# Delta rule: diagonal blocks inverted for one iteration at a time, decays made from spread rows, the order of TensorE's scan changed

## The chip, the cores and the metric

One core of one Trainium2 chip. The metric is the device time of one execution in microseconds; the median of three runs of the kernel before is 4147.08 us (4146.72 to 4147.59). Engines: TensorE (PE), VectorE (DVE), ScalarE (ACT), GpSimd (POOL), and SyncE (SP), which here only issues DMA transfers.

## What is computed

Two layers on x (4 sequences of 512 tokens, 256 channels), each with a layer norm, a mixer and a feed-forward part. The change is in the first mixer, a gated delta rule with 16 key heads and two value heads to each, head size 128:

```python
def step(S, inp):
    q_t, k_t, v_t, b_t, d_t = inp
    Sk = jnp.einsum('bhi,bhipj->bhpj', k_t, S)
    dv = b_t[..., None] * (v_t - Sk)
    upd = jnp.einsum('bhi,bhpj->bhipj', k_t, dv)
    S = S * d_t[:, :, None, :, None] + upd
    o = jnp.einsum('bhi,bhipj->bhpj', q_t, S)
    return (S, o)
```

q, k and v come from a projection and a causal convolution of four taps; q and k are normalised; d = exp(-softplus(a) exp(A_log)). The output is scaled by its root mean square, gated with silu(z) and projected back to 256 channels. Behind it come a feed-forward part with spline weights, an attention and a quantised feed-forward part, which the change does not touch.

## The kernel before, in words

The delta rule works in chunks of 128 tokens. One iteration is one key head (hk, 0 to 15) and one sequence (b, 0 to 3): 64 iterations, the first 60 in a hardware loop over hk with four bodies, the last four written out. An iteration has 4 chunks x 2 value heads = 8 units (U), in two groups of four. For each unit a lower triangular 128x128 matrix I - Nt has to be inverted, with Nt[t, s] = -beta k_t k_s exp(decay from s to t); a similar matrix attT gives the outputs within the chunk. Then the scan runs over the four chunks: times_state (k and q times the state S, 568 and 570), right_side on VectorE (1066), solve (576), scale_u (1074), update (582, and 1084 on VectorE), output (589).

**Look-ahead.** While iteration it scans, its body also prepares the keys of iteration it+3 (AHEAD = 3): projection (442), copy and taps, squares and norms, decays, products (475) and the triangles Nt and attT (996). It also prepares the values of it+1 (project_vz, 454).

**Decays.** GpSimd's spread_gates (870) multiplies the logarithms of the gates with a triangle into gm (128x1024). TensorE's decays (465, 466) sums gm over tokens in fp32 and adds a mask in bf16, into a PSUM bank, once for each group; ScalarE (exp_decays, 735) takes the exponential of a bank into E.

**Block inverses.** The four 32x32 diagonal blocks of Nt of each unit are inverted by substitution on GpSimd, the rest by products on TensorE (levels). The blocks travel through DRAM. blocks_out (373) writes those of an iteration in four transfers of 32 KB. pair_in (381, 382) reads those of two iterations: dg, one whole block on each of 64 partitions, twice, and W, each second row of a block. GpSimd's substitute (896, 899) then does 60 dependent operations and adds the diagonal (904). inverses_out (389) writes W in two transfers, and inverses_in (396) reads the inverses into XTa for each of the two iterations in four transfers of 32 KB. A substitution for a pair is split: steps 1 to 12 at the end of the even body, 13 to 30 within the odd one.

**GpSimd's order in a body:** scale_outputs (881, 883: the root mean square, and O of the iteration before scaled), wo times a half at b = 1 (925), spread_gates, substitution (part 2, odd b), root_norms (876), substitution (part 1, even b). TensorE needs the scaled O for turn_outputs (491), which stands about a third into its own body, with the halves of the output projection (498) later in the scan.

**SP's order in a body:** wkq at b = 0; at odd b the inverses out and in; blocks out; at even b the pair in; at b = 2 wo_raw (430) and wvz (432). A wait in SP's queue holds up all that is behind it.

**First stage.** The gates of all 64 iterations are computed at once (first_norm_and_gates); before the loop a prologue prepares the keys of iterations 0 to 2 and the substitution of the first pair.

Of the kernel before, what the change touches and what calls it, by code (L numbers as in the profile page):

```python
# [31 lines left out]
NB = P // BLK  # L32
ITERS = NK * B
# [81 lines left out]
def first_norm_and_gates(nc, sem, banks, keep, ins):  # L115
# [3 lines left out]
    with ExitStack() as ctx:  # L119
        def sb(n, shape, dt=FP32):  # L120
# [10 lines left out]
                 (keep["normw"][:], ins["norm_w"]), (dtb[:], ins["dt_bias"].partition_broadcast(P)),  # L131
# [45 lines left out]
        def _(pe):  # L177
# [9 lines left out]
            for n, w in enumerate((BEFORE, UPTO, AFTER, ALL)):  # L187
                nc.tensor.matmul(banks[4 + n][:], tri[:, w, :], lg[:], start=True, stop=True).then_inc(pe_step, 1)

        @block.vector  # L190
        def _(dve):
# [3 lines left out]
            for n, dst in enumerate((nb, na)):  # L195
                for k in range(2):
# [19 lines left out]
            nc.vector.tensor_copy(quantity(G_LOG), flat(lg[:]))  # L216

            nc.vector.tensor_copy(keep["eye_b"][:], ident[:])
            nc.vector.tensor_scalar(keep["negmask"][:].rearrange("p (u t) -> p u t", u=GU), tri[:, AFTER, :].unsqueeze(1).broadcast_to((P, GU, P)),
                                    -30000.0, None, ALU.mult)  # L220
# [6 lines left out]
            dve.wait_ge(act_step, 9)  # L227
            nc.vector.tensor_scalar(quantity(G_NPREV), quantity(G_NPREV), -1.0, None, ALU.mult)


def delta_rule(nc, sem, banks, keep, ins):
# [9 lines left out]
    tri, negmask, eye_b, ones1 = (keep[k] for k in ("tri", "negmask", "eye_b", "ones1"))  # L241
    with ExitStack() as ctx:
# [25 lines left out]
        W = sb("W", [P, BLK // 2, BLK])  # L268
        tmp = sb("tmp", [P, BLK // 2 * BLK // 2])
        halfw = sb("halfw", [P, 1])  # L270
        ones2 = sb("ones2", [P, 2])
# [22 lines left out]
        EB, AB = banks[2], [banks[3], banks[2]]  # L294
# [11 lines left out]
        e_ready, e_stored, a_ready = s_("e_ready"), s_("e_stored"), s_("a_ready")  # L306
        lt_stored, att_stored = s_("lt_stored"), s_("att_stored")
        lt_written, sub_loaded, sub_step, sub_done, w_written = (s_(n) for n in ("lt_written", "sub_loaded", "sub_step", "sub_done", "w_written"))
# [14 lines left out]
        INITS = 15  # L323
        NORMS = 5
        AHEAD = 3
        STEPS_A = 12
# [39 lines left out]
        def _(sp):  # L366
            def blocks_out(h, b):

                j = number(h, b)
                sp.wait_ge(lt_stored, j * 2 + 2)  # L370
                for n in range(NB):
                    here = slice(n * BLK, (n + 1) * BLK)
                    sp.dma_start(ins["lt_blocks"][b // 2, b % 2, :, n].rearrange("u r c -> r u c"), Nt[b][here, :, here]).then_inc(lt_written, 16)

            def pair_in(h, b):

                sp.wait_ge(lt_written, (number(h, b) + 1) * 16 * NB)
                pair = ins["lt_blocks"][b // 2]
                for half in range(2):
                    rows = slice(half * HALF, (half + 1) * HALF)  # L380
                    sp.dma_start(dg[rows], pair.rearrange("i u n r c -> (i u n) r c")).then_inc(sub_loaded, 16)
                    sp.dma_start(W[rows], pair.rearrange("i u n (m two) c -> two (i u n) m c", two=2)[half]).then_inc(sub_loaded, 16)

            def inverses_out(h, b):

                sp.wait_ge(sub_done, h * 2 + b // 2 + 1)
                for half in range(2):
                    rows = slice(half * HALF, (half + 1) * HALF)
                    sp.dma_start(ins["xt_blocks"][b // 2].rearrange("i u n (m two) c -> two (i u n) m c", two=2)[half], W[rows]).then_inc(w_written, 16)
                sp.wait_ge(w_written, (h * 2 + b // 2 + 1) * 32)  # L390

            def inverses_in(b):

                for n in range(NB):
                    here = slice(n * BLK, (n + 1) * BLK)
                    sp.dma_start(XTa[b % 2][here, :, here], ins["xt_blocks"][b // 2, b % 2, :, n].rearrange("u r c -> r u c")).then_inc(xta_loaded[b % 2], 16)
# [6 lines left out]
            pair_in(0, 1)  # L403
            blocks_out(0, 2)
            inverses_out(0, 1)
            sp.wait_ge(inits, INITS)
            inverses_in(0)
            inverses_in(1)

            def body(hk, b, final):  # L410
                it = number(hk, b)
                keys = keys_of(hk, b, final)
                if b == 0 and not final:
                    sp.wait_ge(kq_proj, (it + AHEAD + 1) * 2)
                    sp.dma_start(wkq[:], ins["w_kq"][bass.ds(hk + 1, 1)].rearrange("a p h n -> p (a h) n")).then_inc(kq_loaded, 16)
                if b % 2:
                    following = values_of(hk, b, final)
                    if following is not None:
                        inverses_out(*after(*following, 1))
                        sp.wait_ge(x12_ready, it * 2)  # L420
                        inverses_in(following[1])
                        sp.wait_ge(x12_ready, it * 2 + 2)
                        inverses_in(following[1] + 1)
                if keys is not None:
                    blocks_out(*keys)
                    if b % 2 == 0:
                        pair_in(*keys)
# [8 lines left out]
        def _(pe):  # L436
# [21 lines left out]
            def decays(h, b, g):  # L458

                j = number(h, b)  # L460
                if g == 0:
# [1507 lines left out]
```

## Time and profile before

| | |
|---|---|
| Median of three runs | 4147.08 us |
| The profiled execution | 4150.46 us, span 4148.6 us |
| TensorE busy | 3803.0 us, 92% of the span |
| VectorE, ScalarE, GpSimd busy | 2035.0, 1446.3, 1178.2 us |
| Mean granted clock | 0.864 of full |
| Delta rule, start-up included | from 55 to about 2780 us |

Busy times are sums over the whole span. A matmul's time in a row runs from its start to its modelled end, and matmuls overlap, so what one costs is read from the distance of starts. A wait is put down to what came last.

### The profile page before, as it was taken

To read this page: it belongs to the slowest core of one execution; us is meant where nothing else is said; L and a number is where in the kernel's file an instruction comes from. 1 tells how busy PE (TensorE), PEld (TensorE's weight loads), DVE (VectorE), ACT (ScalarE), POOL (GpSimd) and SP (SyncE) were. 2 spreads that over 40 slices of the span, in tenths; PEclk is the share of its full clock that TensorE was granted. 3 is DMA by queue.
4 is the path that set the end of the run, shared out by engine and by line. 5 is a ranking of instruction groups with operands and counts; after the bars stand their busy time and mean duration, and the time that the engine had idled before them with its cause. 6 is when DMAs were issued, how large, how long until landed. Compare 5 with 4: busy or idle time off the path is not lost. (4 is left out here: it accounts for less than half of the span.)

```text
span 4148.6 us, 59631 instructions
## 1 busy us (share of the span) xinstructions
PE 3803.0 (92%) x18944; PEld 2468.4 (59%) x18944; DVE 2035.0 (49%) x5252; ACT 1446.3 (35%) x3943; POOL 1178.2 (28%) x2311
## 2 busy tenths in 40 slices
PE   6799999999999999999999999974989999999989
PEld 4567676766676767766767676752544444444335
DVE  4465656565656565656565656546133232323111
ACT  2344444444444444444444444432101222122221
POOL 1443354334443543443435433510030000000000
PEclk8899999999999999999999999986976565665579
DMA  1111111111111111101011111001010000000000
GB/s 46 19 30 19 35 24 25 27 32 19 30 19 35 24 25 27 33 19 30 19 35 24 25 27 32 16 18 40 0 47 7 1 5 3 4 4 1 1 0 20
DMA packets 297348, 88.00 MB, mean 21 GB/s; under 512 B 276849, under 2 KB 282481, under 8 KB 297073
## 3 DMA queue, kind: packets, MB, share of 16 engines
q1 hardware_dynamic: 296064, 83.78, 9.5%
q8 instruction: 172, 2.82, 0.3%
q14 instruction: 104, 0.84, 0.1%
q10 hardware_dynamic: 1008, 0.56, 0.0%
HBM read 62.52 MB, written 18.87 MB: 20 GB/s over the span
## 5 line engine op out<-in xcount | busy, mean ns | idle before, releaser
L896 POOL TENSOR_TENSOR gd_tmp<-gd_W,gd_dg 128x30 f32<-128x30 f32 (+7 forms) x960 | 330.5, 344 | 660.6 <-DMA gd_W<-lt_blocks 590.3
L454 PE MATMUL bank<-xnT,gd_wvz 128*128 128x512 f32 x1024 | 482.9, 594 | 1.7 <-DVE gd_cvv L941 1.7
L1768 DVE TENSOR_REDUCE at_mx<-bank 128x1 f32<-128x512 f32 (+3 forms) x352 | 209.6, 637 | 492.6 <-PE bank L1572 492.6
L1670 ACT ACTIVATE at_prob<-bank 128x512 f32<-128x512 f32 x320 | 176.2, 595 | 547.6 <-PE bank L1582 273.9
L899 POOL TENSOR_TENSOR gd_W<-gd_W,gd_tmp 128x30 f32<-128x30 f32 (+7 forms) x960 | 344.0, 358 | 75.2
L1565 PE MATMUL bank<-at_k,at_q 8*128 8x512 f32 (+3 forms) x1024 | 353.1, 682 | 8.7 <-DMA at_q<-at_flat 8.7
L941 DVE SCALAR_TENSOR_TENSOR gd_cvv<-bank,gd_cw,gd_cvv 128x511 f32<-128x511 f32 (+2 forms) x384 | 284.4, 741 | 118.2 <-ACT gd_cvv L724 115.8
L1582 PE MATMUL bank<-at_q,at_k 9*128 9x512 f32 x640 | 320.7, 937 | 3.0 <-ACT at_prob L1670 2.9
L941 DVE SCALAR_TENSOR_TENSOR gd_kq<-bank,gd_cw,gd_kq 128x511 f32<-128x511 f32 (+2 forms) x384 | 286.0, 746 | 39.1 <-ACT gd_kq L719 30.3
L454 PEld LDWEIGHTS bank<-xnT,gd_wvz 128*128 128x128 f32 x1024 | 180.6, 191 | 130.4 <-issue 123.7
L442 PE MATMUL bank<-xnT,gd_wkq 128*128 128x512 f32 x512 | 247.9, 609 | 4.8 <-DVE gd_ones L1035 4.8
L498 PE MATMUL bank<-gd_wo,gd_gated 128*128 128x256 f32 x1040 | 249.5, 383 | 1.7 <-DVE x L1024 0.9
L793 ACT ACTIVATE gd_qss<-bank,gd_gt 128x128 f32<-128x128 f32 x384 | 120.2, 364 | 374.8 <-PE bank L570 374.8
L1565 PEld LDWEIGHTS bank<-at_k,at_q 8*128 8x128 f32 x1024 | 162.2, 264 | 138.9 <-DVE at_mx L1768 68.3
L881 POOL TENSOR_TENSOR gd_rms<-gd_ms,gd_halves 128x8 f32<-128x8 f32 x65 | 106.8, 1643 | 468.5 <-DVE gd_ms L1012 468.5
L498 PEld LDWEIGHTS bank<-gd_wo,gd_gated 128*128 128x128 f32 x1040 | 194.7, 192 | 26.9 <-issue 1.6
L491 PE MATMUL bank<-ident,gd_O 128*128 128x128 f32 x520 | 103.8, 336 | 92.9 <-POOL gd_O L883 92.9
L589 PEld LDWEIGHTS bank<-gd_uh,gd_attT 128*128 128x128 f32 x1024 | 158.3, 195 | 42.8 <-issue 30.1
L1074 DVE TENSOR_SCALAR gd_us<-bank,gd_cr 128x128 f32<-128x128 f32 x384 | 116.2, 344 | 133.1 <-PE bank L576 133.1
L876 POOL TENSOR_TENSOR gd_nk<-gd_n,gd_halves 128x4 f32<-128x4 f32 x64 | 64.9, 1014 | 391.0 <-DVE gd_n L972 391.0
L728 ACT ACTIVATE gd_zt<-bank 128x512 f32<-128x512 f32 x128 | 76.5, 597 | 281.5 <-PE bank L454 281.5
L788 ACT ACTIVATE gd_uh<-bank 128x256 f32<-128x256 f32 x256 | 98.5, 385 | 205.3 <-DVE gd_us L1074 143.5
(192 smaller groups left out, 7366.5 us busy)
## 6 DMA issues: line engine op xcount, KB each, us to landing
gd_dg<-lt_blocks SPq DMA_DIRECT2D x64, 256.0 KB, 3.9
gd_wvz<-in_w_vz SPq DMA_DIRECT2D x16, 512.0 KB, 4.3
lt_blocks<-gd_Nt SPq DMA_DIRECT2D x256, 32.0 KB, 1.6
gd_W<-lt_blocks SPq DMA_DIRECT2D x64, 128.0 KB, 3.9
xt_blocks<-gd_W SPq DMA_DIRECT2D x64, 128.0 KB, 2.5
gd_XTa<-xt_blocks SPq DMA_DIRECT2D x256, 32.0 KB, 1.9
spl_basis<-in_spl_basis SPq DMA_DIRECT2D x16, 320.0 KB, 2.9
gd_wkq<-in_w_kq SPq DMA_DIRECT2D x16, 256.0 KB, 2.6
```

What stands on the lines that cost most here:

```text
L442: last = nc.tensor.matmul(PJ[n][:], wkq[:, c, n * D:(n + 1) * D], xnT[:, c, b * T:(b + 1) * T], start=(c == 0), stop=(c == CK - 1))
L454: last = nc.tensor.matmul(PJ[m % 2][:], wvz[:, c, m * D:(m + 1) * D], xnT[:, c, b * T:(b + 1) * T], start=(c == 0), stop=(c == CK - 1))
L498: last = nc.tensor.matmul(YB[:, (n % 2) * C:(n % 2 + 1) * C], gated[:, e, n * P:(n + 1) * P], wo[:, e * C:(e + 1) * C], start=(e == 0), st ...
L589: last = nc.tensor.matmul(QO[:, HH * D + e * D:HH * D + (e + 1) * D], A[:, HH * n + e, :], uh[:, e, :], start=True, stop=True)
L793: last = nc.scalar.activation(qss[:, e, :], QO[:, e * D:(e + 1) * D], ACT.Copy, scale=gt[b][:, G_INCL, HH * n + e:HH * n + e + 1])
L896: nc.gpsimd.tensor_tensor(part, W[:, 0:rows, s:s + 1].broadcast_to((P, rows, cols)), dg[:, s:s + 1, s + 1:].broadcast_to((P, rows, cols)), ...
L899: nc.gpsimd.tensor_tensor(W[:, 0:rows, s + 1:], W[:, 0:rows, s + 1:], part, ALU.add).then_inc(sub_step, 1)
L941: return nc.vector.scalar_tensor_tensor(dst[:, s:], bank[:, 0:T - s], cw[b][:, n, k:k + 1], dst[:, s:], ALU.mult, ALU.add)
L1565: nc.tensor.matmul(SC[n % 3][:, k * keys:(k + 1) * keys], q9[b % 2][32 * th:32 * th + HD, t_, g, i * P:(i + 1) * P], k9[b % 2][32 * th:32 ...
L1582: last = nc.tensor.matmul(PT[n % 2][:].rearrange("p (g t) -> p g t", g=GRP), k9[b % 2][32 * th:32 * th + QK, t_, c * P:(c + 1) * P], q9[b ...
L1670: nc.scalar.activation(prob[:, n % (2 * TH), :], PT[n % 2][:], ACT.Exp, scale=SCALE).then_inc(p_ready, 1)
L1768: nc.vector.tensor_reduce(mx[:, u % 2, h:h + heads], SC[n % 3][:, 0:heads * keys].rearrange("p (g n) -> p g n", g=heads), AX.X, ALU.max).t ...
```

## The change

- The substitution works on one iteration at a time. dg holds each block on four partitions (32 blocks x 4), and each of the four has each fourth row in W, so W is 8 rows of 32 for a partition. W starts from the identity (eye4, a new input) instead of from the loaded rows, so only dg is loaded (four transfers of 128 KB an iteration); there are 31 steps instead of 30, and no addition of the diagonal. The inverses of it+2 are made in body it, in one piece, after the mask and ahead of the norms.
- The decays: the first stage takes the running sums of the logarithms within a chunk, turns them with TensorE and writes them as rows to DRAM (decay_rows). In each body SP spreads the row of iteration it+3 over all partitions into gm (512 KB), GpSimd adds a mask (0 or -1e38) to it, and ScalarE takes exp(gm + bias) for each of eight units, the bias being the negative running sum. TensorE's decays go.
- TensorE's order in the scan: products of the first group ahead of update 0; the first value projection ahead of solution 1; products of the second group between solution 1 and update 1; the first output projection in two halves, ahead of times_state(2) and behind solution 2.

```diff
+def inverse_of(hk, b, final):
+    return None if final and b + 2 >= B else after(hk, b, 2)
 # SP
+def blocks_in(h, b):
+    sp.wait_ge(lt_written, (number(h, b) + 1) * 16 * NB)
+    for k in range(QUARTERS):
+        sp.dma_start(dg[k * BLK:(k + 1) * BLK], ins["lt_blocks"][b % 2].rearrange("u n r c -> (u n) r c")).then_inc(dg_loaded, 16)
 def inverses_out(h, b):
-    sp.wait_ge(sub_done, h * 2 + b // 2 + 1)
+    j = number(h, b)
+    sp.wait_ge(sub_done, j + 1)
+    for k in range(QUARTERS):
+        sp.dma_start(ins["xt_blocks"][b % 2].rearrange("u n (m four) c -> four (u n) m c", four=QUARTERS)[k],
+                     W[k * BLK:(k + 1) * BLK]).then_inc(w_written, 16)
+    sp.wait_ge(w_written, (j + 1) * 16 * QUARTERS)
+def decay_rows(h, b):
+    j = number(h, b)
+    if not isinstance(j, int) or j > 0:
+        sp.wait_ge(e_stored, j * 2)
+    sp.dma_start(gm[:].rearrange("p u t -> p (u t)"), ins["decay_rows"][bass.ds(j, 1)].rearrange("a n -> (a n)").partition_broadcast(P)).then_inc(rows_loaded, 16)
 # SP, before the loop
+decay_rows(0, 0)
 ...
+decay_rows(0, 1)
 blocks_out(0, 0)
+blocks_in(0, 0)
+decay_rows(0, 2)
 blocks_out(0, 1)
 sp.wait_ge(inits, INITS)
+inverses_out(0, 0)
+inverses_in(0)
+blocks_in(0, 1)
 blocks_out(0, 2)
 inverses_out(0, 1)
 inverses_in(1)
+blocks_in(0, 2)
 # SP, body
+    if keys is not None:
+        decay_rows(*keys)
     if b == 0 and not final:
         ...
+    inverse = inverse_of(hk, b, final)
+    if inverse is not None:
+        inverses_out(*inverse)
+        sp.wait_ge(x12_ready, it * 2 + 2)
+        inverses_in(inverse[1])
     if keys is not None:
         blocks_out(*keys)
+        blocks_in(*keys)
 # TensorE, body
     solve(0)
     pe.wait_ge(v_stored, it * 2 + 2)
     turn_outputs(it, 1)
-    if keys is not None:
-        pe.wait_ge(t2_stored[1], it * 2 + 2)
-        decays(*keys, 0)
+    pe.wait_ge(x12_stored[1], it + 1)
+    if keys is not None:
+        products(*keys, 0)
     pe.wait_ge(gated_ready, it * 2 + 1)
     update(0)
     output(0)
-    pe.wait_ge(x12_stored[1], it + 1)
-    if keys is not None:
-        products(*keys, 0)
     pe.wait_ge(gated_ready, it * 2 + 2)
     if keys is not None:
         sum_squares(*keys)
     times_state(1)
-    if keys is not None:
-        decays(*keys, 1)
-    solve(1)
     if values is not None:
         project_values(0)
+    solve(1)
+    if keys is not None:
+        products(*keys, 1)
     update(1)
     output(1)
-    if keys is not None:
-        products(*keys, 1)
+    project_chunk(0)
     times_state(2)
     if values is not None:
         project_values(1)
     solve(2)
-    project_outputs(it, 0)
+    project_chunk(1)
     update(2)
 # ScalarE
 def exp_decays(h, b, g):
-    act.wait_ge(e_ready, j * 2 + g + 1)
+    act.wait_ge(gm_ready, j + 1)
-    nc.scalar.activation(group(E, g)[:, :, 1:], units(EB[:]), ACT.Exp).then_inc(e_stored, 1)
+    for u in range(GU * g, GU * (g + 1)):
+        last = nc.scalar.activation(E[:, u, 1:], gm[:, u, :], ACT.Exp, bias=gt[b][:, G_LOG, u:u + 1])
+    last.then_inc(e_stored, 1)
 # GpSimd
+def mask_decays(h, b):
+    j = number(h, b)
+    pool.wait_ge(rows_loaded, j * 16 + 16)
+    nc.gpsimd.tensor_tensor(gm[:], gm[:], lowmask[:].unsqueeze(1).broadcast_to((P, U, P)), ALU.add).then_inc(gm_ready, 1)
+def substitute(h, b):
+    j = number(h, b)
+    step = j * SUB_STEPS
+    if not isinstance(j, int) or j > 0:
+        pool.wait_ge(w_written, j * 16 * QUARTERS)
+    nc.gpsimd.tensor_tensor(W[:], eye4[:], eye4[:], ALU.mult).then_inc(sub_step, 1)
+    for s in range(BLK - 1):
+        rows, cols = s // QUARTERS + 1, BLK - 1 - s
+        part = tmp[:, 0:rows * cols].rearrange("p (m c) -> p m c", c=cols)
+        if s == 0:
+            pool.wait_ge(dg_loaded, j * 16 * QUARTERS + 16 * QUARTERS)
+        pool.wait_ge(sub_step, step + 2 * s + 1)
+        nc.gpsimd.tensor_tensor(part, W[:, 0:rows, s:s + 1].broadcast_to((P, rows, cols)),
+                                dg[:, s:s + 1, s + 1:].broadcast_to((P, rows, cols)), ALU.mult).then_inc(sub_step, 1)
+        pool.wait_ge(sub_step, step + 2 * s + 2)
+        last = nc.gpsimd.tensor_tensor(W[:, 0:rows, s + 1:], W[:, 0:rows, s + 1:], part, ALU.add)
+        last.then_inc(sub_step if s < BLK - 2 else sub_done, 1)
 # GpSimd, before the loop
+for b in range(2):
+    substitute(0, b)
 # GpSimd, body
     scale_outputs(it)
     ...
     if keys is not None:
+        mask_decays(*keys)
+    if inverse_of(hk, b, final) is not None:
+        substitute(*inverse_of(hk, b, final))
     if keys is not None:
         root_norms(*keys)
 # first stage
+# VectorE, behind the gates' last exponential
+nc.vector.tensor_copy(na[:], banks[5][:]).then_inc(dve_step, 1)
+nc.vector.tensor_scalar(quantity(G_LOG), flat(banks[5][:]), -1.0, None, ALU.mult)
 nc.vector.tensor_scalar(quantity(G_NPREV), quantity(G_NPREV), -1.0, None, ALU.mult)
+dve.wait_ge(pe_step, 6)
+nc.vector.tensor_copy(mx[:], banks[0][:]).then_inc(dve_step, 1)
+# TensorE: four transposes of na into banks[0]
+# SP
+sp.wait_ge(dve_step, 8)
+sp.dma_start(ins["decay_rows"].rearrange("(n i) (u t) -> (i u) n t", n=N // P, u=U), mx[:].rearrange("p (n t) -> p n t", t=P)).then_inc(keep["rows_written"], 16)
+sp.wait_ge(keep["rows_written"], 16)
```

## Rows read from the trace of the kernel before

**Rows 1.** Stretches: busy us (instructions) by engine, PEclk, DMA share, GB/s.
```profile
100.00:2770.00 2670.00, 2479.39 (x14505) 1847.80 (x14505) 1580.15 (x4166) 1152.48 (x3384) 1101.77 (x2251) 0.96 0.13 26
...
1028.00:1034.00 6.00, 6.00 (x23) 4.37 (x23) 1.99 (x4) 1.88 (x4) 5.43 (x10) 0.50 0.01 3
```

**Rows 2.** Timeline of ScalarE, one copy of each iteration (start us, duration us, ...).
```profile
150.16 0.59 ACT L818 ACTIVATE gd_ktok<-bank 128x512 f32<-128x512 f32 x1
...
1061.47 0.59 ACT L818 ACTIVATE gd_ktok<-bank 128x512 f32<-128x512 f32 x1
...
1099.78 0.59 ACT L818 ACTIVATE gd_ktok<-bank 128x512 f32<-128x512 f32 x1
...
2638.94 0.59 ACT L818 ACTIVATE gd_ktok<-bank 128x512 f32<-128x512 f32 x1
```

**Rows 3.** Timeline of iteration 21 at the scaled O, and who waited for L883.
```profile
1025.37 1.90 POOL L883 TENSOR_TENSOR gd_O<-gd_O,gd_rms 128x1024 f32<-128x1024 f32 x1
...
1027.41 0.68 PE L491 MATMUL bank<-ident,gd_O 128*128 128x128 f32 x4 [3.04 <-POOL gd_O L883]
...
  PE bank L491: 92.9, 31
```

**Rows 4.** Timeline of iteration 22, the scan's first links.
```profile
1069.53 0.65 PE L555 MATMUL bank<-gd_XTb,gd_T 64*64 64x64 f32 x8 [0.53 <-issue]
...
1071.09 1.02 PE L465 MATMUL bank<-gd_gm,tri 128*128 128x512 f32 x2
...
1072.16 0.59 PE L582 MATMUL bank<-gd_us,gd_ktok 128*128 128x256 f32 x2
...
1076.76 0.63 ACT L793 ACTIVATE gd_qss<-bank,gd_gt 128x128 f32<-128x128 f32 x2 [3.13 <-PE bank L570]
...
1082.03 0.70 PE L568 MATMUL bank<-gd_S,gd_kq 128*128 128x256 f32 x2 [0.34 <-DVE gd_S L1084]
```

**Rows 5.** Timeline of GpSimd in a substitution.
```profile
1032.05 0.41 POOL L896 TENSOR_TENSOR gd_tmp<-gd_W,gd_dg 128x128 f32<-128x128 f32 x1
1032.54 0.46 POOL L899 TENSOR_TENSOR gd_W<-gd_W,gd_tmp 128x128 f32<-128x128 f32 x1
...
1045.33 0.22 POOL L896 TENSOR_TENSOR gd_tmp<-gd_W,gd_dg 128x15 f32<-128x15 f32 x1
1045.62 0.23 POOL L899 TENSOR_TENSOR gd_W<-gd_W,gd_tmp 128x15 f32<-128x15 f32 x1
```

**Rows 6.** Timeline of SP, which issues the transfers.
```profile
715.31 1.25 SPq L389 DMA_DIRECT2D xt_blocks<-gd_W  x2
...
718.61 3.77 SPq L396 DMA_DIRECT2D gd_XTa<-xt_blocks  x8
...
755.70 1.78 SPq L373 DMA_DIRECT2D lt_blocks<-gd_Nt  x4
...
758.69 0.49 SPq L381 DMA_DIRECT2D gd_dg<-lt_blocks  x1
759.24 0.59 SPq L382 DMA_DIRECT2D gd_W<-lt_blocks  x1
...
761.30 0.59 SPq L430 DMA_DIRECT2D gd_wo_raw<-in_w_out  x1
```

**Rows 7.** DMA issues: count, KB each, median us from issue to landing.
```profile
gd_wvz<-in_w_vz SPq DMA_DIRECT2D x16, 512.0 KB, 4.3
...
lt_blocks<-gd_Nt SPq DMA_DIRECT2D x256, 32.0 KB, 1.6
...
x<-in_x SPq DMA_DIRECT2D x4, 512.0 KB, 6.7
```

**Rows 8.** Timeline around the first iteration.
```profile
110.11 0.24 POOL L896 TENSOR_TENSOR gd_tmp<-gd_W,gd_dg 128x30 f32<-128x30 f32 x1
...
142.89 1.11 PE L602 MATMUL bank<-ident,gd_XTa 128*128 128x128 f32 x4 [21.86 <-DMA gd_XTa<-xt_blocks]
...
157.04 0.66 PE L491 MATMUL bank<-ident,gd_O 128*128 128x128 f32 x4
```

More of the change, by code:

```diff
@@ L32 @@
 NB = P // BLK
+QUARTERS = P // (U * NB)
 ITERS = NK * B
@@ L188, in _ @@
                 nc.tensor.matmul(banks[4 + n][:], tri[:, w, :], lg[:], start=True, stop=True).then_inc(pe_step, 1)
+            pe.wait_ge(dve_step, 7)
+            for n in range(N // P):
+                last = nc.tensor.transpose(banks[0][:, n * P:(n + 1) * P], na[:, n * P:(n + 1) * P], ident[:])
+            last.then_inc(pe_step, 1)
         @block.vector
@@ L456, in project_vz @@
                 last.then_inc(vz_proj, 1)
-            def decays(h, b, g):
-                j = number(h, b)
-                if g == 0:
-                    pe.wait_ge(gm_ready, j + 1)
-                else:
-                    pe.wait_ge(e_stored, j * 2 + 1)
-                nc.tensor.matmul(EB[:], tri[:, AFTER, :], group(gm, g).rearrange("p u t -> p (u t)"), start=True, stop=False)
-                nc.tensor.matmul(EB[:], eye_b[:], negmask[:], start=False, stop=True).then_inc(e_ready, 1)
             def products(h, b, g):
@@ L496, in project_outputs, with project_chunk @@
                 for n in (2 * k, 2 * k + 1):
-                    for e in range(HH):
-                        last = nc.tensor.matmul(YB[:, (n % 2) * C:(n % 2 + 1) * C], gated[:, e, n * P:(n + 1) * P],
-                                                wo[:, e * C:(e + 1) * C], start=(e == 0), stop=(e == HH - 1))
-                last.then_inc(y_ready, 1)
+                    project_chunk(n)
+            def project_chunk(n):
+                for e in range(HH):
+                    last = nc.tensor.matmul(YB[:, (n % 2) * C:(n % 2 + 1) * C], gated[:, e, n * P:(n + 1) * P],
+                                            wo[:, e * C:(e + 1) * C], start=(e == 0), stop=(e == HH - 1))
+                if n % 2:
+                    last.then_inc(y_ready, 1)
             pe.wait_ge(inits, INITS)
@@ L672, in body @@
                 if keys is not None:
-                    products(*keys, 1)
+                    pe.wait_ge(norms, j * NORMS + 1)
+                if b:
+                    pe.wait_ge(wo_ready, hk + 1)
+                project_chunk(0)
                 times_state(2)
@@ L883, in scale_outputs @@
                 nc.gpsimd.tensor_tensor(O[:], O[:], rms[:].unsqueeze(2).broadcast_to((P, U, D)), ALU.mult).then_inc(o_scaled, 1)
-            def substitute(pair, steps):
-                last = BLK - 2
-                for s in steps:
-                    rows, cols = (s + 1) // 2, BLK - 1 - s
-                    before = pair * (2 * last) + 2 * (s - 1)
+            def substitute(h, b):
[6 more added lines that the diff above has]
+                    rows, cols = s // QUARTERS + 1, BLK - 1 - s
@@ L891, in substitute @@
                     part = tmp[:, 0:rows * cols].rearrange("p (m c) -> p m c", c=cols)
-                    if s == 1:
-                        pool.wait_ge(sub_loaded, pair * 64 + 64)
-                    else:
-                        pool.wait_ge(sub_step, before)
+                    if s == 0:
+                        pool.wait_ge(dg_loaded, j * 16 * QUARTERS + 16 * QUARTERS)
+                    pool.wait_ge(sub_step, step + 2 * s + 1)
                     nc.gpsimd.tensor_tensor(part, W[:, 0:rows, s:s + 1].broadcast_to((P, rows, cols)),
@@ L897, in substitute @@
                                             dg[:, s:s + 1, s + 1:].broadcast_to((P, rows, cols)), ALU.mult).then_inc(sub_step, 1)
-                    pool.wait_ge(sub_step, before + 1)
-                    nc.gpsimd.tensor_tensor(W[:, 0:rows, s + 1:], W[:, 0:rows, s + 1:], part, ALU.add).then_inc(sub_step, 1)
-                if last in steps:
-                    pool.wait_ge(sub_step, pair * (2 * last) + 2 * last)
-                    for half in range(2):
-                        diagonal = W[:].rearrange("p m c -> p (m c)")[:, half::BLK + 2]
-                        last_one = nc.gpsimd.tensor_tensor(diagonal, diagonal, ones2[:, half:half + 1].broadcast_to((P, BLK // 2)), ALU.add)
-                    last_one.then_inc(sub_done, 1)
+                    pool.wait_ge(sub_step, step + 2 * s + 2)
```

87 lines of the change are left out of this document (21 added, 66 removed).

## The prediction

> **What bounds the kernel now.** I began with the table of stretches. In the delta rule (100 to 2770 us) TensorE is busy 2479 of 2670 us [rows 1], and an iteration has no room for anything else to set the pace, except in one place. The times at which the same instruction comes back in each iteration [rows 2] show two kinds: the pair shown is 38.31 us apart, and between iteration 0 and iteration 60 the mean is (2638.94 - 150.16) / 60 = 41.48 us, so every second one takes 44.65. The timeline there [rows 3] shows why: GpSimd, which has done the first half of the pair's substitution ahead of the scaling of O, ends that scaling only at 1027.3; TensorE stood idle for 3.04 us at its turn of O. 31 such waits cost 92.9 us by the view of the line. After it the granted clock is 0.50 (the 1.2 GHz level) for 6 us [rows 1], and the rest of the 6.3 us comes from there: 2.5 us of wait (3.04 less the 0.53 that the other kind of iteration idles near there too [rows 4]) and 3.8 us of clock. So TensorE bounds 38.3 us, and GpSimd's order costs 3.2 us per iteration on the average.
>
> **TensorE's part of the change.** A group of decays (two passes fp32, one bf16) starts at 1071.09 and the next instruction at 1072.16 [rows 4]: 1.07 us, two groups, **-2.14 us** per iteration. They also covered links of the scan. Right side 1 and its solution now have a projection between them (four passes of 512 columns, longer than a group of decays), so that link is covered. Between solution 1 and update 1 stand products instead of that projection, which just cover the scaling on VectorE. The third link ends in the wait of 0.34 us at 1082.03 [rows 4]; what VectorE does ahead of the state's update (a tap that waits for ScalarE's copy of the values, behind the solution's copy) is now later against TensorE, and half of the output projection (0.87 us) takes the place of the products. I put +0.2 there, and +0.3 for the update after solution 2, which half a projection covers where a whole one did. TensorE alone: 38.3 - 2.1 + 0.5 = **36.7 us**. ScalarE takes eight exponentials of 128x128 for two of 128x512; at the 0.63 us for two of its scaled copies of that size [rows 4] a group is 1.2 us instead of 0.60, beside TensorE's products and sums of squares: nothing on the path, 0.6 us if that cover went.
>
> **GpSimd's part.** The substitution of an iteration is now 62 operations on (s//4+1)*(31-s) elements, s = 0 to 30: 3120 element steps in all. From start to start such an operation takes 0.29 us at 15 elements and 0.49 at 128 [rows 5], so 0.265 + 0.00177 n: 62 x 0.265 + 3120 x 0.00177 = 22.0; through the sizes between I read 22.5. Setting W from the identity (256 elements) is 0.65, the mask on gm (1024 elements, as the scaling of O with its 1.90 in rows 3) 1.9. With 3.6 for the outputs and 1.0 for the norms GpSimd is busy 29.7 us per iteration (before: 19.6). It fits in 36.7, and the scaling of O now stands behind nothing that TensorE waits for: the wait and the half clock of every second iteration go, **-3.2 us** on the average.
>
> **The queue's part, and the new bound.** SP's order per iteration is now: decay rows (it+3); inverses out (it+2), which wait for the substitution; wait until they are written; inverses in; blocks out (it+3); wait until written; blocks in. What follows is the decay rows of it+4. GpSimd's next mask waits for those rows, its next substitution stands behind the mask, and the next "inverses out" waits for the substitution. Nothing of this ring overlaps itself. One turn, from the end of a substitution:
> - inverses out: four transfers of 32 KB, like the four of blocks out, where from 755.70 to the first issue behind their wait at 758.69 it is 3.0 us [rows 6] (the larger ones now, two of 128 KB: 715.31 to 718.61, 3.3): 3.0
> - inverses in: half of eight issues in 3.77 [rows 6]: 1.9
> - blocks out: 3.0
> - blocks in, four issues at the 0.55 of 758.69 to 759.24: 2.2
> - decay rows, 512 KB to 128 partitions, one DRAM row read 128 times: no such transfer is in the trace. Bounds: 1.6 (32 KB) and 6.7 (the inputs x, four of 512 KB in the queue together); nearest is wvz, 512 KB to 128 partitions, 4.3 [rows 7], which I take, as the 512 KB of blocks ahead have 2.2 us to drain
> - mask with its start 2.0, W 0.65, substitution 22.5.
>
> Sum **39.55 us**. It is over the 36.7 of TensorE, so the ring sets the pace; before, one substitution served two iterations and no ring existed. Every fourth iteration SP also issues wo_raw and wvz ahead of the decay rows (0.59 for the first [rows 6], with the second and the gaps 1.1 us; SP is by then behind TensorE's last projection, so its wait is over), and their 768 KB share the transfer (nothing to 4.3, I take 1): +2.1/4 = 0.5. And TensorE, waiting about 3 us in an iteration, falls to the half clock again; at 3.8 us a time it needs 40.5 in such an iteration, about a turn, and now and then is the later one: +0.3 (0 to 1). Pace **40.4 us** against 41.48: -1.08 over the 60 turns from iteration 0 to 60, **-65 us**.
>
> What is late next where the ring binds: the mask of iteration it+3, hence the exponentials on ScalarE, behind which its copy of the first output is queued; TensorE's second product with the state waits for that copy.
>
> The transfers are where the Trainium skill speaks against this change. Here a 32 KB transfer lands in 1.6 us [rows 7]. "DMA: Bandwidth & Descriptors", in its rules for kernel authors, advises to coalesce and says that under 64 KB one pays mostly overhead; its anatomy of a DMA gives about 2.0 us fixed and the bytes at 436 GB/s (a fit for GpSimd's queue). An estimate by that page: 3.4 us for each of the two hops through DRAM, 3.2 for the decay rows, a turn 0.3 us shorter than mine, so 4084 us.
>
> **Start and end.** Behind the gates' exponentials stand now two PSUM copies, four transposes, a third copy and a write of 256 KB that is waited for: +6 (nearest 1.6 to 4.3 for the landing). Three groups of decays leave the prologue's chain at half clock: -3 x 2.14 = -6.4. Substitution 0 therefore begins near the 110.1 of now [rows 8], ends at 133, its inverses are in at 139.5: TensorE starts iteration 0 some 3 us before its 142.89. But substitution 1 stands ahead of the first scaling of O: blocks in land at 143.5, it ends at 166, the scaling at 170, against the turn of O at 157.04 [rows 8]. Behind it SP brings inverses 1 (5 us), blocks 2 and the decay rows (6.5): the first mask in the loop ends near 179, where the exponentials of iteration 0 began some 4 us behind that turn, at 161. **+18 us**, once, and +2 for the end.
>
> **Sum** on the profiled execution (4150.5 us for a span of 4148.6): 4150.5 + 18 + 2 - 65 = 4105.5. It was 3.4 above the median of the runs, 4147.1; with the same offset **4102 us**.
>
> **The rivals.**
> 1. Slower: the decay rows queue behind the blocks as the four x transfers did, at 6.7 us. Place: between SP's last issue and GpSimd's mask. Turn 42.8, 4102 + 60 x 2.4 = 4246. It decides from a landing of about 5.2 us (a turn of 41.3, where 20 us of start are no longer paid back). For it: 512 KB of blocks go to 32 partitions each just ahead, and one DRAM row is read 128 times. Against it: wvz at 4.3 has traffic beside it too. 0.23, with the smaller overruns of the same place.
> 2. TensorE bounds after all: the hops are shorter than here, or the ring overlaps somewhere; 36.7 us, 4102 - 60 x 3.7 = 3880. For it: GpSimd has only 29.7 us of work. Against it: every wait of the ring is in the diff. 0.08.
> 3. The ring eats just what is saved (41.0 to 41.3 us): 4138 to 4156, no change. 0.09.
> The forecast, a turn of 38.7 to 41.0: 0.60.
>
> **How the numbers follow.** A measurement tells some 0.2% (8 us) from no change. Faster: 0.60 + 0.08 = 0.68; same 0.09; slower 0.23. The bounds of the rows' landing alone give turns of 37.7 to 42.8; for 8 in 10 I take 38.7 to 41.9, that is 4000 to 4192. Left out: TensorE as the bound, and the far end of rival 1.
>
> **What would show it.** Right: no wait at the turn of O from iteration 1 on; an even distance between iterations near 40; GpSimd's mask waiting for a transfer in every iteration; TensorE waiting at the second product with the state, with stretches at the half clock. Each term of the turn can be read from SP's and GpSimd's rows. Wrong: distances near 36.7 with a full clock (rival 2), or decay rows that land later than 5 us (rival 1); substitutions far from 22.5 us would upset the sum in either direction.

## The result, and the profile after

The changed kernel takes **4191.08 us** (median of four runs, 4182.78 to 4194.86) against 4147.1: 1.0103 times the time of before, with a 95% interval of 1.0086 to 1.0121. It is slower by 44 us, where 4102 us and "faster" were forecast. The profiled execution took 4188.64 us, its span is 4186.8, and the mean granted clock is 0.854 (0.864 before).

From the page of the changed kernel: the span, busy times by engine, two groups of its part 5 (busy, mean ns | idle before, releaser), and from part 6 the transfers (count, KB each, median us from issue to landing).

```profile
span 4186.8 us, 63650 instructions
...
PE 3718.2 (89%) x18564; PEld 2375.6 (57%) x18564; DVE 2059.0 (49%) x5250; ACT 1517.5 (36%) x4327; POOL 1668.6 (40%) x4359
...
L877 POOL TENSOR_TENSOR gd_gm<-gd_gm,lowmask 128x1024 f32<-128x1024 f32 x64 | 150.0, 2344 | 663.3 <-DMA gd_gm<-decay_rows 663.3
...
L581 PE MATMUL bank<-gd_S,gd_kq 128*128 128x256 f32 x384 | 142.5, 458 | 174.4 <-ACT gd_O L848 174.0
...
gd_gm<-decay_rows SPq DMA_DIRECT2D x64, 512.0 KB, 4.1
gd_dg<-lt_blocks SPq DMA_DIRECT2D x256, 128.0 KB, 2.6
...
lt_blocks<-gd_Nt SPq DMA_DIRECT2D x256, 32.0 KB, 1.7
...
xt_blocks<-gd_W SPq DMA_DIRECT2D x256, 32.0 KB, 2.0
```

TensorE is busy 85 us less and the kernel is longer, so it must wait somewhere. GpSimd's mask (L877) waits 663 us for the decay rows, over ten in each of the 64 iterations, and TensorE's second product with the state (L581) stands idle for 174 us behind ScalarE's copy of an output (L848). The wait for the scaled O [rows 3] is down from 92.9 us to 19.8, in two waits, 14.6 of it in one.

The timeline of ScalarE in the changed kernel, the copy that marks an iteration [as rows 2]: iterations 0, 1 and 60.

```profile
147.09 0.59 ACT L827 ACTIVATE gd_ktok<-bank 128x512 f32<-128x512 f32 x1
...
206.51 0.59 ACT L827 ACTIVATE gd_ktok<-bank 128x512 f32<-128x512 f32 x1
...
2678.09 0.59 ACT L827 ACTIVATE gd_ktok<-bank 128x512 f32<-128x512 f32 x1
```

The first distance is 59.42 us, where it was 38.3; the other 59 have a mean of (2678.09 - 206.51) / 59 = **41.89 us**, and 41.53 in the kernel before ((2638.94 - 188.48) / 59, from the same copy). So the difference of the profiled executions, 4188.64 - 4150.46 = 38.2 us, is 59 x 0.36 = 21.1 of pace, 21.1 of first turn, 3.1 won by the earlier iteration 0, and 1 won behind.

One turn of the ring is read in the timeline of GpSimd and SP of the changed kernel. L882 on GpSimd follows the last step of a substitution; L877 is the mask.

```profile
1083.22 1.02 POOL L882 TENSOR_TENSOR gd_nk<-gd_n,gd_halves 128x4 f32<-128x4 f32 x1
1083.30 2.54 SPq L397 DMA_DIRECT2D xt_blocks<-gd_W  x4
...
1087.31 1.80 SPq L405 DMA_DIRECT2D gd_XTa<-xt_blocks  x4
...
1089.24 2.72 SPq L384 DMA_DIRECT2D lt_blocks<-gd_Nt  x4
...
1093.20 1.71 SPq L390 DMA_DIRECT2D gd_dg<-lt_blocks  x4
...
1095.18 0.36 SPq L412 DMA_DIRECT2D gd_gm<-decay_rows  x1
...
1098.76 2.34 POOL L877 TENSOR_TENSOR gd_gm<-gd_gm,lowmask 128x1024 f32<-128x1024 f32 x1 [9.95 <-DMA gd_gm<-decay_rows]
...
1101.06 0.61 POOL L897 TENSOR_TENSOR gd_W<-eye 128x256 f32<-128x256 f32 x1
1101.74 0.24 POOL L904 TENSOR_TENSOR gd_tmp<-gd_W,gd_dg 128x31 f32<-128x31 f32 x1
...
1123.86 1.02 POOL L882 TENSOR_TENSOR gd_nk<-gd_n,gd_halves 128x4 f32<-128x4 f32 x1
```

From 1083.22 to 1123.86 are 40.64 us, and each stretch between two of these starts is a term of the prediction's sum. The same distances over 57 turns:

| term | forecast | this turn | mean of 57 |
|---|---|---|---|
| end of the substitution to the first issue | in the next | 0.08 | 0.08 |
| inverses out and written | 3.0 | 4.01 | 4.38 |
| inverses in, issues | 1.9 | 1.93 | 2.07 |
| blocks out and written | 3.0 | 3.96 | 3.50 |
| blocks in, issues | 2.2 | 1.98 | 2.34 |
| decay rows, issue to mask | 4.3 | 3.58 | 4.41 |
| mask, identity, substitution | 25.15 | 25.10 | 25.09 |
| sum | 39.55 | 40.64 | 41.87 |

The ring accounts for the whole pace: 41.87 from its terms, 41.89 from the iterations. These are means. The distances between iterations are uneven, on the average 38.1, 41.4, 41.3 and 46.7 us from one body of a pass to the next; the turns of the ring itself lie closer together, at 40.7 to 42.0 us, and 43.7 where the issues of wo_raw and wvz fall into them.

What TensorE sees, in the waits of the changed kernel between 210 and 2600 us (engine, line <- released by: us in total, times, longest), in the timeline at one such wait, and in two stretches behind it. L743 is the exponential of the decays.

```profile
PE bank L581 <- ACT gd_O L848: 158.8, 54, 7.1
PE bank L613 <- issue: 31.3, 14, 2.4
```

```profile
1101.21 1.28 ACT L743 ACTIVATE gd_E<-gd_gm,gd_gt 128x128 f32<-128x128 f32 x4 [3.20 <-POOL gd_gm L877]
...
1102.39 0.36 ACT L848 ACTIVATE gd_O<-bank 128x256 f32<-128x256 f32 x1
...
1102.81 0.70 PE L581 MATMUL bank<-gd_S,gd_kq 128*128 128x256 f32 x2 [1.98 <-ACT gd_O L848]
```

```profile
1104.00:1108.00 4.00, 4.00 (x12) 2.17 (x10) 0.60 (x2) 1.91 (x9) 3.12 (x12) 0.64 0.00 0
...
1110.00:1124.00 14.00, 13.64 (x58) 9.17 (x58) 12.11 (x36) 5.91 (x24) 11.03 (x40) 1.00 0.01 2
```

This is how the ring reaches TensorE: ScalarE waits 3.20 us for the late mask, its copy of the output stands behind the four exponentials, and TensorE waits for the copy. There are 54 such waits, about one in an iteration, of 2.9 us each. In the stretch that begins 1.2 us behind this one the granted clock is 0.64, a mixture of the two levels, and some microseconds later it is 1.00 (2.4 GHz).

### The profile page after: what moved, and what is told of

The parts are those of the page before. It is cut to its first block and busy times, and to the rows that moved or that the text cites. A ratio compares the mean times of both kernels' runs of the same rounds, so it can differ in the third digit from the quotient of the medians.

```text
span 4186.8 us, 63650 instructions
## 1 busy us (share of the span) xinstructions
PE 3718.2 (89%) x18564; PEld 2375.6 (57%) x18564; DVE 2059.0 (49%) x5250; ACT 1517.5 (36%) x4327; POOL 1668.6 (40%) x4359
## 5 line engine op out<-in xcount | busy, mean ns | idle before, releaser
L907 POOL TENSOR_TENSOR gd_W<-gd_W,gd_tmp 128x60 f32<-128x60 f32 (+24 forms) x1984 | 561.8, 283 | 156.4 <-POOL gd_tmp L904 0.7
L904 POOL TENSOR_TENSOR gd_tmp<-gd_W,gd_dg 128x60 f32<-128x60 f32 (+24 forms) x1984 | 547.4, 276 | 168.7 <-DMA gd_dg<-lt_blocks 12.3
L474 PE MATMUL bank<-xnT,gd_wvz 128*128 128x512 f32 x1024 | 557.7, 673 | 1.5 <-DVE gd_cvv L943 1.5
L877 POOL TENSOR_TENSOR gd_gm<-gd_gm,lowmask 128x1024 f32<-128x1024 f32 x64 | 150.0, 2344 | 663.3 <-DMA gd_gm<-decay_rows 663.3
L474 PEld LDWEIGHTS bank<-xnT,gd_wvz 128*128 128x128 f32 x1024 | 214.5, 219 | 168.1 <-issue 152.7
L581 PE MATMUL bank<-gd_S,gd_kq 128*128 128x256 f32 x384 | 142.5, 458 | 174.4 <-ACT gd_O L848 174.0
L510 PE MATMUL bank<-gd_wo,gd_gated 128*128 128x256 f32 x1040 | 260.2, 384 | 1.7 <-DVE x L1026 0.9
L743 ACT ACTIVATE gd_E<-gd_gm,gd_gt 128x128 f32<-128x128 f32 x512 | 162.5, 391 | 248.7 <-POOL gd_gm L877 248.7
L1713 POOL TENSOR_TENSOR at_flat<-at_ta,at_tb 128x512 f32<-128x512 f32 (+1 forms) x12 | 15.1, 1260 | 544.7 <-DVE at_tb L1742 544.7
L581 PEld LDWEIGHTS bank<-gd_S,gd_kq 128*128 128x128 f32 x384 | 75.6, 213 | 205.5 <-ACT gd_O L848 197.8
```

The costliest lines, as they stand in the source:

```text
L474: last = nc.tensor.matmul(PJ[m % 2][:], wvz[:, c, m * D:(m + 1) * D], xnT[:, c, b * T:(b + 1) * T], start=(c == 0), stop=(c == CK - 1))
L510: last = nc.tensor.matmul(YB[:, (n % 2) * C:(n % 2 + 1) * C], gated[:, e, n * P:(n + 1) * P], wo[:, e * C:(e + 1) * C], start=(e == 0), st ...
L581: nc.tensor.matmul(QO[:, 0:HH * D], kq[b][:, 1, n * P:(n + 1) * P], flat(S[:]), start=True, stop=True).then_inc(qs_ready, 1)
L743: last = nc.scalar.activation(E[:, u, 1:], gm[:, u, :], ACT.Exp, bias=gt[b][:, G_LOG, u:u + 1])
L904: nc.gpsimd.tensor_tensor(part, W[:, 0:rows, s:s + 1].broadcast_to((P, rows, cols)), dg[:, s:s + 1, s + 1:].broadcast_to((P, rows, cols)), ...
L907: last = nc.gpsimd.tensor_tensor(W[:, 0:rows, s + 1:], W[:, 0:rows, s + 1:], part, ALU.add)
```

## The experiments

All times are against the kernel before, timed on the same chip (medians there 4150.6 us for the first four runs and 4150.0 for the others). "Turn" is the mean distance of ScalarE's copy over the 59 iterations from 1 to 60; the changed kernel has 41.89.

| run | median us | ratio (95% interval) | turn |
|---|---|---|---|
| rows earlier | 3920.5 | 0.9448 (0.9432 to 0.9464) | 37.51 |
| identity ahead of the mask | 4166.4 | 1.0030 (1.0011 to 1.0048) | 41.51 |
| more work on TensorE | 4206.4 | 1.0137 (1.0115 to 1.0159) | 42.18 |
| substitution alone | 4028.2 | 0.9703 (0.9686 to 0.9719) | 39.19 |
| blocks first | 3914.2 | 0.9434 (0.9404 to 0.9465) | 37.50 |
| the same, old order on TensorE | 3971.9 | 0.9556 (0.9526 to 0.9586) | 38.33 |
| two heads in a pass | 3895.2 | 0.9375 (0.9347 to 0.9402) | 36.97 |
| waiting later | 4133.9 | 0.9957 (0.9939 to 0.9976) | 40.81 |
| four heads in a pass | 3863.2 | 0.9314 (0.9293 to 0.9335) | 36.69 |
| scaling ahead as well | 3854.6 | 0.9281 (0.9258 to 0.9304) | 36.68 |

**Is it the ring? The rows one turn earlier.** The theory: the ring of SP's queue and GpSimd sets the pace. The rival: the changed TensorE order, or the half clock, costs the time by itself. The edit takes one link out of the ring and leaves all the work: the rows of it+4 are asked for ahead of the inverses of it+2.

```diff
 # SP, before the loop
+decay_rows(0, 3)
 inverses_out(0, 0)
 # SP, body
-    if keys is not None:
-        decay_rows(*keys)
+    if not final:
+        decay_rows(hk + 1, b)
     if inverse is not None:
         inverses_out(*inverse)
```

> SP issues the decay rows of iteration it+4 in body it, ahead of the inverses out, as soon as the exponentials of it+3 are done; nothing else differs from the changed kernel. Theory (the ring SP - transfers - GpSimd sets the pace, 41.9 us a turn from iteration 1 on): the landing of the rows (about 4.4 us on the average), the mask (2.34) and the setting of W (0.65) leave the ring, the landing of the blocks (2.6) takes their place: a turn of about 37, close to TensorE's own 36.7, so about 3920 us. Rival (the 512 KB of rows per iteration slow the other transfers, or TensorE at the half clock is the bound): the traffic is the same, so the pace stays above 40.5 us and the time above 4110.

Measured: 3920.5 us. The timeline of GpSimd and SP with the rows asked for earlier:

```profile
1049.53 1.02 POOL L883 TENSOR_TENSOR gd_nk<-gd_n,gd_halves 128x4 f32<-128x4 f32 x1
...
1061.71 2.36 POOL L878 TENSOR_TENSOR gd_gm<-gd_gm,lowmask 128x1024 f32<-128x1024 f32 x1
...
1080.33 0.36 SPq L412 DMA_DIRECT2D gd_gm<-decay_rows  x1
```

The mask has no bracket: it waits for nothing, and the rows are issued before the substitution has ended. The turn is 37.51 and TensorE sets it. This is the case that the prediction called rival 2, and with one line of SP's queue moved the change is worth 5.5%. The ring is shown as the cause, and the other theory falls: TensorE's order and all of its work are the changed kernel's.

**Less and more in the ring.** Two edits of known size. The first sets W from the identity while GpSimd waits for the rows (0.61 to 0.68 us less in the ring). The second repeats the products of the first key projection, so that TensorE has 1.7 us more in each iteration; they give the same sums.

```diff
 # GpSimd, body, first edit
+    if inverse_of(hk, b, final) is not None:
+        identity(*inverse_of(hk, b, final))
     if keys is not None:
         mask_decays(*keys)
 # TensorE, second edit
-    project_kq(*keys, n)
+    project_kq(*keys, n, 2 - n)
```

> GpSimd sets W to the identity ahead of the mask instead of behind it, where it waits for the decay rows anyway. Ring: a turn is shorter by the 0.65 us of that instruction, 60 x 0.65 = 39 us, so about 4152. Rival (TensorE's part, or its clock, sets the pace): no difference, 4191.

> TensorE does the first key projection of each body twice (the second time over the same result): 1.72 us more work per iteration at the full clock. Ring: TensorE has 5 us to spare in a turn, so at most some 15 us over the whole, about 4200. Rival (TensorE with its stretches at the half clock sets the pace): 60 x 1.72 = 103 us more, about 4290.

Measured: 4166.4 and 4206.4 us. The first saves 25 us of the 39 expected. By the same distances as in the table its mask, identity and substitution are 24.51 (-0.58), but the two writes take 4.47 and 3.64 (+0.23 together), so some 0.35 is left of a turn (0.38 by the copies). Why the writes differ is taken up below. The second adds 103 us of TensorE's work and costs 15: the waits at L581 fall from 158.8 us to 96.8. What lies beside the ring is nearly free, what lies in it counts. Both directions agree with the ring.

**The parts of the change.** The kernel before with the new block inverses alone (decays and TensorE's order as they were):

```diff
 # SP, body
-    if b % 2:
-        following = values_of(hk, b, final)
-        ...
+    inverse = inverse_of(hk, b, final)
+    if inverse is not None:
+        inverses_out(*inverse)
+        sp.wait_ge(x12_ready, it * 2 + 2)
+        inverses_in(inverse[1])
     if keys is not None:
         blocks_out(*keys)
-        if b % 2 == 0:
-            pair_in(*keys)
+        blocks_in(*keys)
```

> The kernel before with the new block inverses only (one iteration at a time, fourth rows, from the identity); decays on TensorE and TensorE's order as before. Ring: without decay rows and mask a turn is 22.5 + 4.3 + 2.05 + 3.5 + 2.0 + 2.6 = 37 us, less than TensorE's 38.3, so the odd iterations lose their 6.3 us and nothing is put in their place: 4147 - 60 x 3.1 + 15 = about 3975. Rival (the smaller and more numerous substitutions and transfers cost the time themselves): the pace stays at 41 or above, 4150 or more.

Measured: 4028.2 us, 53 more than expected. Three iterations in four take 38.31 us, as forecast; the fourth takes 42.0 as a mean. Its row in the timeline is at TensorE's first instruction of a pass of the hardware loop:

```profile
1096.17 0.65 PE L602 MATMUL bank<-ident,gd_XTa 128*128 128x128 f32 x4 [2.34 <-issue]
```

It waits for nothing that the profile shows. I had not foreseen this; it is followed up below. Still, this part of the change alone makes the kernel 3% faster, and the whole of it 1% slower.

The whole stretch from 1000 to 1400 us of three kernels, in the windows (busy and instructions of PE, PEld, DVE, ACT, POOL, then the granted clock, DMA share, GB/s). The changed kernel:

```profile
1000.00:1400.00 400.00, 364.24 (x2152) 266.53 (x2153) 239.55 (x623) 185.73 (x569) 235.90 (x625) 0.94 0.17 44
```

The substitution alone:

```profile
1000.00:1400.00 400.00, 386.40 (x2316) 287.11 (x2315) 255.62 (x678) 185.00 (x543) 253.43 (x699) 0.99 0.14 32
```

The rows earlier:

```profile
1000.00:1400.00 400.00, 383.59 (x2309) 283.83 (x2308) 267.00 (x710) 202.14 (x628) 261.55 (x712) 0.99 0.19 48
```

Where the ring binds, the clock is 0.94, and every engine does less in 400 us than with the rows earlier; where TensorE binds it is 0.99.

**Blocks first, and TensorE's order undone.** The next edit also takes the blocks' hop ahead of the inverses out (SP then waits for the substitution itself before it overwrites dg). On that kernel, whose ring has room to spare, TensorE's order is then put back to that of before, without the decays.

```diff
 # SP, body
+    if keys is not None:
+        blocks_out(*keys)
+        sp.wait_ge(sub_done, it + 3)
+        blocks_in(*keys)
     if inverse is not None:
         inverses_out(*inverse)
         ...
         inverses_in(inverse[1])
-    if keys is not None:
-        blocks_out(*keys)
-        blocks_in(*keys)
```

> As e1 (decay rows early), and SP also sends the blocks out and in ahead of the inverses out, so that the next substitution waits for one read only. Ring theory: e1 already ran at TensorE's own pace (36.55 us, with one iteration in four of 40.5), so a shorter ring brings nothing in the loop; only the start gains, as substitution 1 no longer waits for inverses 0 to go out and in: about 6 us, 3914. Rival (part of e1's 40.5 us iterations, or of its pace, still comes from the ring): up to 60 us less.

> As e5, with TensorE's instructions in the scan in the order of the kernel before (without the decays). With TensorE as the bound the order shows: the link from right side 1 to solution 1 has nothing beside it any more, 0.5 us per iteration, against 0.3 us that the new order leaves open behind solution 2: 10 to 30 us slower than e5. Rival (the order itself carries most of what the change saves on TensorE): 60 us or more slower. In the changed kernel, where the ring sets the pace, it would show nothing.

Measured: 3914.2 and 3971.9 us. The first moves the first turn (47.4 us for 59.4) and not the pace (37.50 for 37.51): in the normal iterations nothing of SP's is left on TensorE's path. The second is 58 us slower, over the 10 to 30 expected, and the rival of 60 or more came nearer: a normal iteration is 37.23 us for 36.55. Its timeline has two of the links opened, on VectorE's subtraction and its scaling:

```profile
1052.05 0.70 PE L597 MATMUL bank<-gd_us,gd_ktok 128*128 128x256 f32 x2 [0.27 <-DVE gd_us L1076]
...
1056.98 0.71 PE L591 MATMUL bank<-gd_R,gd_XTb 128*128 128x128 f32 x4 [0.27 <-DVE gd_R L1068]
```

So taking out the decays is worth 38.31 - 37.23 = 1.08 us of their 2.14, and the new order 0.68 more. The two rows account for 0.54 of that; their waits come 57 and 58 times in this kernel, and neither in the one with the new order nor in the one with the substitution alone, where decays stood in the scan.

**Can the ring be shortened where it stands?** The order of the changed kernel, but SP waits for the inverses to be written behind the blocks' hop and not ahead of it.

```diff
 def inverses_out(h, b):
     ...
-    sp.wait_ge(w_written, (j + 1) * 16 * QUARTERS)
-def inverses_in(b):
+def inverses_in(j, b):
+    sp.wait_ge(w_written, (j + 1) * 16 * QUARTERS)
 # SP, body: inverses_out, blocks_out, blocks_in, and only then inverses_in
```

> The changed kernel, with the order of SP alone altered: inverses out, blocks out, blocks in, and only then the wait for the written inverses and the inverses in. The ring loses the wait behind the last of the four issues, 1.5 us of the 4.0 of that hop, and the instruction fetches that fall into it: a turn of 40.3 instead of 41.9, about 4096 us. Rival (TensorE's half clock fills whatever the ring gives): less than 30 us.

Measured: 4133.9 us, a gain of 57, of the 95 expected; the rival's bound of 30 is passed. By the same distances the hop of the inverses out gives 1.5 us, as expected, but the inverses in, now with the wait ahead of them, take 2.5 for 2.1, and the turn is 40.8. One wait out of the ring turns "slower" into 0.4% faster than before (0.9957, interval 0.9939 to 0.9976).

**The edge of a pass.** The row of 2.34 us comes back once for each pass of the loop but the first; the changed kernel has it too (L613 in its waits, 14 times, 31.3 us), and so has the kernel before (14 times, 1.9 to 2.5 us). If it belongs to the pass and not to the fourth sequence, it must become rarer with more bodies in a pass.

```diff
-with eng.Fori(0, NK - 1) as hk:
-    for b in range(B):
-        body(hk, b, False)
+with eng.Fori(0, (NK - 1) // 4) as four:
+    for h in range(4):
+        for b in range(B):
+            body(four * 4 + h, b, False)
+# heads 12 to 14 written out
```

> As e5, with two key heads (eight bodies) per pass of the hardware loop: 7 passes instead of 15, head 14 written out. Theory: the 4 us that one iteration in four has in e1 and e4 (a wait of 2.4 us put down to issue at TensorE's first instruction of a pass, then a stretch at the lower clock) is paid at the loop's edge: 8 edges fewer, 32 us, about 3880. Rival (it belongs to what body 2 or 3 does: wo_raw, wvz, wkq or the inverses for b = 0): it stays once in four iterations, same time as e5.

> As e7, with four key heads (16 bodies) per pass: 3 passes, heads 12 to 14 written out. If the 4 us belong to the edge of the loop, four or five edges fewer than e7: 16 to 20 us less, about 3878. If longer passes cost instruction fetches of their own (e7 gained 19 us where 32 were expected), nothing or a loss: 3895 or more.

Measured: 3895.2 with 8 bodies in a pass and 3863.2 with 16, from 3914.2 with 4. Timeline of the last, all rows of this kind from the loop:

```profile
739.42 0.65 PE L621 MATMUL bank<-ident,gd_XTa 128*128 128x128 f32 x4 [2.28 <-issue]
...
1328.27 0.65 PE L621 MATMUL bank<-ident,gd_XTa 128*128 128x128 f32 x4 [2.08 <-issue]
```

The stretches of the same kernel at the first of them:

```profile
740.00:744.00 4.00, 4.00 (x10) 2.05 (x9) 0.73 (x3) 1.68 (x5) 2.93 (x2) 0.57 0.24 41
744.00:748.00 4.00, 4.00 (x28) 3.05 (x26) 2.30 (x5) 1.84 (x5) 3.84 (x5) 1.00 0.18 66
```

The forecasts were 3880 and 3878; the second gained more than I had expected, the first less. Two rows where there were 14, at iterations 16 and 32, which take 40.7 and 38.9 us. The edge belongs to the pass. With the stretch at the lower clock behind it (0.57 above) it costs some 4 us each time: (3914.2 - 3863.2) / 12 passes fewer = 4.2. The medians alone give 2.4 us a pass for the first step and 8 for the second, but by the turns it is 59 x (37.50 - 36.97) / 8 = 3.9 and 59 x (36.97 - 36.69) / 4 = 4.1. The rest lies outside the loop: in the profile of the kernel with two heads in a pass the first turn is 1.8 us longer than with one, and the part behind the last copy, which no edit touches, takes 1415.5 us for 1404.9 and 1404.4 in the other two. The Trainium skill, "Runtime: NRT & Kernel Launch", under instruction fetch mechanics, says that a taken branch to a target outside of what is held forces a fetch before execution goes on; these rows agree with that, though no run here shows the fetch itself to be what TensorE waited for.

**The first turn.** The last edit scales the first O between the two substitutions of the prologue, so that TensorE's turn of O in iteration 0 doesn't wait for the second.

```diff
 # GpSimd, before the loop
-for b in range(2):
-    substitute(0, b)
+substitute(0, 0)
+scale_outputs(0)
+substitute(0, 1)
 # body: scale_outputs(it + 1) at its end, for scale_outputs(it) at its start
```

> As e9, and GpSimd scales the outputs for iteration 0 ahead of substitution 1 instead of behind it. In e5 the first iteration took 47.4 us, 10.9 more than the pace; now TensorE finds its O, and waits only for the exponentials of the first mask in the loop, which stands behind substitution 1: 4 to 8 us less than e9. Rival (the mask is as late as before and sets the first iteration alone): same time as e9.

Measured: 3854.6 us (3845.6 to 3882.5), 8.6 less than its predecessor in the medians, with overlapping intervals; in the profile the first turn is 41.62 for 47.46 us. The forecast was 4 to 8 us, and the first turn agrees with it; the whole time alone would not show it. It is the lowest median, 7.2% under the kernel before and 8.0% under the changed one.

## Why the prediction was wrong, point by point

**What bounds: right.** The ring of SP's waits, the transfers and GpSimd sets the pace, the wait at the turn of O is gone, and TensorE waits at the second product with the state for ScalarE's copy, behind which the clock drops. Taking one link away gave 270 us back. One of the signs named for it did not come: the distances between iterations are not even near 40 but go from 38.1 to 46.7 over the four bodies, and only their mean follows the ring.

**TensorE alone: right.** 36.7 forecast, 36.55 measured in a normal iteration once the ring is opened. The split was off: the decays give 1.08 and not 2.14, and the order, booked as +0.5 for links left open, gives 0.68 more. The -3.2 us for the wait at the turn of O is right for normal iterations (38.31), but with the substitution alone the mean turn is 39.19: 0.9 of it was the edge of a pass, which was there before and stays.

**The start: right.** Iteration 0 starts at 139.64 (142.89 before, "some 3 us" earlier), the first O is scaled at 168.5 (170), and the first mask in the loop ends at 179.9 (179). These are the rows of the changed kernel's timeline:

```profile
139.64 1.11 PE L613 MATMUL bank<-ident,gd_XTa 128*128 128x128 f32 x4 [18.88 <-DMA gd_XTa<-xt_blocks]
...
166.58 1.90 POOL L889 TENSOR_TENSOR gd_O<-gd_O,gd_rms 128x1024 f32<-128x1024 f32 x1
...
177.57 2.34 POOL L877 TENSOR_TENSOR gd_gm<-gd_gm,lowmask 128x1024 f32<-128x1024 f32 x1 [9.10 <-DMA gd_gm<-decay_rows]
```

The first turn is longer by 21.1, less the 3.1 of the earlier start: 18, as forecast. For the end +2 stood there, and it was -1.

**The failed step: the price of the hops through DRAM in the ring's sum, first of all "inverses out: four transfers of 32 KB, like the four of blocks out", at 3.0.** It measured 4.38 as a mean and 4.0 without disturbance. Their pattern is not that of blocks out: the four issues take 2.54 us of SP (1.78 in rows 6), and they land in 2.0 us, not 1.6. The nearer row was the other line that writes inverses, 715.31 to 718.61 with its 3.3 [rows 6]; I chose by size. What differs between the two hops of equal size is the line, and with it the access pattern; no run varied the pattern alone. Even the 3.3 would have been 0.7 short. The rest of the miss is spread: blocks out 3.50 for 3.0 (3.0 to 3.1 in the half of the turns in which no instruction packet overlaps them, see the last section), inverses in 2.07, blocks in 2.34 with the fourth iteration's extra issues in it, the rows 4.41, the first issue 0.08. The sum is 41.87 against 40.35 (39.55 + 0.5 + 0.3): **+1.5 us a turn**. In the profiled executions the pace was forecast at -65 us and came out at +21, the end is 3 us better than forecast, and together that is 83 us. The medians lie 89 us from the forecast, since the profiled execution is 2.4 us under its median, where 3.4 above was assumed. The clock's term of 0.3 was nothing, as the ring covered it; the term for wo_raw and wvz, 2.1 in every fourth turn, holds (43.7 us for 40.7 to 42.0).

**Why the sign went with it.** By the prediction's own numbers the 18 us of start are paid back only below a turn of about 41.2, some 0.8 above the forecast. Five waits on transfers, each read to some tenths from one row, add up to more than that. The range held 4191 by 1 us, which is no merit of the sum, and the chance of 0.23 for slower stood on rival 1, whose place was wrong: the rows land in 4.1 us. The chance should have been put on the sum of all hops, not on one.

**The rule about small transfers.** Four transfers of 32 KB take 3.5 to 4.4 us as means to be written, where the 512 KB of the rows, from issue to mask, take 4.41. The Trainium skill, "DMA: Bandwidth & Descriptors", in its rules for kernel authors, says that under 64 KB one pays mostly overhead, and these rows agree. My estimate from its anatomy of a DMA, 3.4 us for a hop, fits the blocks and is 1 us short for the inverses, so the 4084 us it gave was farther off than my own sum.

## What to carry to other kernels

Draw the ring before costing a change: if every wait on a transfer is queued behind the last, the turn is their sum, and moving one issue a turn earlier can be worth more than the arithmetic saved (here 270 us for one line, where the kernel lost 44 without it). Compare a forecast pace with the break-even pace, and if the distance is smaller than the number of hops times the error of one, the sign is open. Take a hop's price from a row with the same access pattern as well as the same size, and from many turns.

## What the hardware showed unexpectedly

- **Instruction fetches beside waited writes.** In 60 turns of the changed kernel the inverses' write took 3.99 to 4.02 us in all 38 in which no packet of the instruction queues overlapped it, and 5.02 as a mean (3.90 to 5.77) in the 22 with one. For the blocks' write: 3.01 to 3.10 us in 31 turns without and 4.07 as a mean (3.08 to 4.96) in 29 with one. Two windows of the changed kernel in the DMA view (queue, kind: packets, MB, share); the first is the blocks' write from 1129.87 to 1134.20 us, the second that from 1048.58 to 1051.54.

```profile
q1 hardware_dynamic: 1634, 0.20, 28.8%
q8 instruction: 1, 0.02, 2.0%
```

```profile
q1 hardware_dynamic: 1595, 0.19, 40.3%
```

  So 0.4 us of the inverses' mean and 0.4 of the blocks', over half of the 1.5 that the sum was short, coincide with such packets. In the kernel before such a packet overlapped only one of the 29 waited writes of the blocks between 200 and 2600 us, and all 29 took 2.98 to 3.04 us, so no row there gave a warning. This may also be why the hops differ between kernels and between the four bodies. It is read from where they coincide; no experiment moved a fetch.
- **The edge of a pass** of the hardware loop: 1.9 to 2.8 us without work on TensorE, in every kernel here, and a stretch at a lower clock, some 4 us in all where TensorE sets the pace. In the changed kernel, with 14 such waits, the ring's terms still give the whole pace: it hides there.
- **GpSimd's mask** takes 2.34 us on 1024 elements, where the scaling of O takes 1.90 on as many [rows 3].
